# A graph attention layer on one core: edge counts as 12 small accumulating products instead of one product, a mask and a maximum

## The chip, the cores and the metric

The kernel runs on one core of one Trainium2 chip. The metric is the device time of one execution in microseconds (us). TensorE is called PE, VectorE DVE, ScalarE ACT, GpSimd POOL and SyncE SP, as in the profile; PEld is PE's loading of weights (its stationary operand).

## What is computed

One layer of graph attention with one head over 50000 nodes of 256 features and 25000 edges of 128 features, sorted by destination, then a residual sum and a layer norm. The reference, cut to what matters:

```python
h = x @ Wn.T + bn
e = edge_attr @ We.T + be
xj = h[src]
a = leaky_relu(sum((xj + e) * attn, -1), 0.01)
m = segment_max(a, dst, N)
a = exp(a - m[dst])
a = a / (segment_sum(a, dst, N)[dst] + 1e-16)
out = relu(segment_sum(xj * a, dst, N))
result = layernorm(x + out)
```

A node without an edge gets no message, and so no bias `bn` either: the kernel needs to know for every node whether any edge ends at it. The change is in the part that finds this out.

## The kernel before, in words

The nodes are cut into 313 spans of 160 (`SPAN`, index g) for the gathering of edges and into 391 tiles of 128 (index t) for the projection and the norm. A span's edges fit one window of 128 rows.

- **Start, to about 83 us.** DVE and PE compute the edges' terms, POOL fetches index tables, SP and ACT issue transfers.
- **Main loop.** Every engine runs its own copy of a loop over the tiles t (`for t in range(LAST_STEP)` or `range(NT)`), and a table of constants at the top of the file says at which t each piece is done. POOL gathers the source rows of a span into a ring of 64 (`G`, line 723) and, once for 16 tiles, takes the inverse root of their variances (`rstd`, line 752). DVE scores the rows (line 1131), does the softmax of a batch of 16 to 32 spans in small steps, makes for each span a weight matrix `M` (line 1361), adds a projected tile to x (`add_up`, line 1403) and takes its statistics (line 1409). PE aggregates a span (`A` from `G` and `M`, line 1026, 2 products of 160 columns, each recorded as two passes) and projects a tile (`R` from `AT` and `WT`, line 1036, 2 products of 256 columns, also in two passes each). ACT copies `A` to `AT` (line 869), seeds one of four output banks `R` with the bias times the flag of a node that has edges (`seed`, line 878) and applies the norm (line 885). A seed of tile t waits for DVE's `add_up` of tile t-4, so PE can be ahead of DVE by a few tiles only.
- **The flags.** They are made for 12 spans (15 tiles, `MS` and `MT`) at a time, in 27 groups m (`NM`), each a few tiles ahead of its use. A destination's place in its span, 0 to 159, is split into a high part of 10 values (`HS`) and a low part of 16 (`LOW`). In slot 1 of a group's 15 tiles DVE writes one-hot columns of both for the edges of the 12 spans (`hot`, line 1369, two instructions). In slot 3 PE multiplies them (`count_edges`, line 992): 120 columns of `hot_high` as weights by 192 columns of `hot_low` give all 12 x 12 pairs of spans, of which only the 12 pairs of a span with itself are wanted. In slot 5 DVE masks the rest (`counted`, line 1377) and takes the maximum over the 12 candidates (`edges_at`, line 1380). In slot 6 it spreads the result out (`place_edges`, `edges_of`, line 1386), in slot 8 PE makes a table of 128 x 15 of it (`spread_counts`, line 998), and in slot 10 DVE cuts that to 0 or 1 (`mark_nodes`, line 1393), which the seeds read. The first group is done ahead of the loop.

All engines issue their instructions in the order in which they are written. Fallback branches (`Else`) for inputs that do not fit the windows are not run here.

Of the kernel before, what the change touches and what calls it, by code (L numbers as in the profile page):

```python
# [34 lines left out]
BF16 = mybir.dt.bfloat16  # L35
I32 = mybir.dt.int32
ACT = mybir.ActivationFunctionType
AX = mybir.AxisListType

P = 128  # L40
# [56 lines left out]
LOW, MT, MS = 16, 15, 12  # L97
HS, HT = SPAN // LOW, P // LOW
MR_ROWS = MS * HS
NM = (NT + MT - 1) // MT  # L100
HOT_SLOT, COUNT_SLOT, MASKED_SLOT, EDGES_SLOT, SPREAD_SLOT, HAS_SLOT = 1, 3, 5, 6, 8, 10

WT_AT, DWIN_AT, DWIN_BACK_AT, TURN_AT, SRC_AT, PARTS_AT = 6, 10, 24, 8, 9, 11
CHECK_AT, SCORES_AT, FLAG_AT, WEIGHTS_AT, ZERO_FIRST = 18, 21, 20, 2, 4
# [91 lines left out]
def gnn_kernel(nc, x, src, dst, edge, Wn, bn, We, be, attn, out):  # L196
    with ExitStack() as ctx:
        def sb(name, shape, dt=F32):
            return ctx.enter_context(nc.sbuf_tensor(name, shape, dt))
# [28 lines left out]
        own_i = sb("own_i", [P, 1], I32)  # L228
        own_low_i = sb("own_low_i", [P, 1], I32)
        own_f = sb("own_f", [P, 1])  # L230
        own_span = sb("own_span", [P, MS, LOW], BF16)
        own_tile = sb("own_tile", [P, MT], BF16)
        own_high = sb("own_high", [P, HT, LOW], BF16)
        ones_sq = sb("ones_sq", [P, P])
# [76 lines left out]

        G = sb("G", [P, RG, D])
        M = sb("M", [P, MR, SPAN])
        hot_high = sb("hot_high", [P, MS, HS], BF16)
        hot_low = sb("hot_low", [P, MS, LOW], BF16)
        counted = sb("counted", [P, MS, LOW], BF16)
        edges_at = sb("edges_at", [P, LOW], BF16)
        edges_of = sb("edges_of", [P, HT, LOW], BF16)
        has_col = sb("has_col", [P, NM * MT])
        junk = sb("junk", [P, JUNK, D], BF16)  # L320
# [57 lines left out]
        R = [ps(f"R{i}", [P, 512]) for i in range(4)]  # L378
        pS = ps("pS", [P, 512])
        pC = ps("pC", [P, 512])  # L380
        counts, has = pC[0:MR_ROWS, 0:MS * LOW], pC[:, MS * LOW:MS * LOW + MT]

        turning = [pC, A[0]]
        pe_terms = R[1][:, 0:NECH * 2]
# [289 lines left out]
        def _(pool):  # L674
# [12 lines left out]
            pool.wait_ge(s_iota, 1)  # L687
            pool.affine_select(out=ident[:, :], in_=ident[:, :], compare_op=ALU.not_equal, fill=1.0,
                               base=0, pattern=[[-1, P]], channel_multiplier=1).then_inc(s_const, 1)
            pool.memset(own_span[:, :, :], 1.0).then_inc(s_own, 1)  # L690
            pool.memset(own_tile[:, :], 1.0).then_inc(s_own, 1)
            for i, (mask, n, rest) in enumerate(((own_span[:, :, :], HS, [[0, LOW]]), (own_tile[:, :], HT, []))):
                count = (MS, MT)[i]
                pool.wait_ge(s_own, 2 + 2 * i)
                pool.affine_select(out=mask, in_=mask, compare_op=ALU.is_ge, fill=0.0, base=0,
                                   pattern=[[-n, count]] + rest, channel_multiplier=1).then_inc(s_own, 1)
                pool.wait_ge(s_own, 3 + 2 * i)
                pool.affine_select(out=mask, in_=mask, compare_op=ALU.is_ge, fill=0.0, base=n - 1,
                                   pattern=[[n, count]] + rest, channel_multiplier=-1).then_inc(s_own, 1)

            pool.wait_ge(s_rowidx, 1)
            for k in range(TB):
# [211 lines left out]
        def _(pe):  # L914
# [72 lines left out]
            def count_edges(m):  # L987

                pe.wait_ge(s_hot, 2 * (m + 1))
                if m:  # L990
                    pe.wait_ge(s_has, m)
                pe.matmul(counts, hot_high[:, :, :], hot_low[:, :, :], start=True, stop=True,
                          skip_group_check=True).then_inc(s_count, 1)

            def spread_counts(m):

# [41 lines left out]
                mm.then_inc(s_proj, 1)  # L1038

            with pe.If(windows_fit(pe)):  # L1040
                pe.wait_ge(s_own, 6)
                pe.wait_ge(s_WT, 1)
                pe.wait_ge(s_srcidx, 1)
                pe.wait_ge(s_cready, 5)
                mark_banks()
                count_edges(0)
                spread_counts(0)
                turn_scores(0)
                turn_alphas(0)
                for g in range(need(0) + 1):  # L1050
                    aggregate(g)
                for t in range(NT):
                    m, slot = t // MT + 1, t % MT
                    if slot == COUNT_SLOT and m < NM:
                        count_edges(m)
                    if slot == SPREAD_SLOT and m < NM:
                        spread_counts(m)
                    for g in range(need(t) + 1, need(t + 1) + 1):
                        aggregate(g)
                    if t in TURN:  # L1060
                        turn_scores(TURN.index(t))
                    if t in BACK:
                        turn_alphas(BACK.index(t))
                    project(t)
# [38 lines left out]
        def _(dve):  # L1103
# [260 lines left out]
            def hot(m):  # L1364

                if m:
                    dve.wait_ge(s_count, m)
                for i, to, n in ((0, hot_high, HS), (1, hot_low, LOW)):
                    dve.tensor_tensor(to[:, :, :],
                                      part[:, i, m * MS:(m + 1) * MS].unsqueeze(2).broadcast_to([P, MS, n]),  # L1370
                                      iota_bf[:, 0:n].unsqueeze(1).broadcast_to([P, MS, n]), ALU.is_equal)\
                        .then_inc(s_hot, 1)

            def mask_counts(m):

                dve.wait_ge(s_count, m + 1)
                dve.tensor_tensor(counted[0:MR_ROWS, :, :], counts.rearrange("p (a b) -> p a b", b=LOW),
                                  own_span[0:MR_ROWS, :, :], ALU.mult).then_inc(s_masked, 1)
                dve.wait_ge(s_masked, m + 1)
                dve.tensor_reduce(edges_at[0:MR_ROWS, :], counted[0:MR_ROWS, :, :].rearrange("p a b -> p b a"),  # L1380
                                  AX.X, ALU.max).then_inc(s_edges_at, 1)

            def place_edges(m):

                dve.wait_ge(s_edges_at, m + 1)
                dve.tensor_tensor(edges_of[0:MR_ROWS, :, :],
                                  edges_at[0:MR_ROWS, :].unsqueeze(1).broadcast_to([MR_ROWS, HT, LOW]),
                                  own_high[0:MR_ROWS, :, :], ALU.mult).then_inc(s_edges_of, 1)

            def mark_nodes(m):  # L1390
# [55 lines left out]
                    .then_inc(s_offset, 1)  # L1446

            with dve.If(windows_fit(dve)):
                dve.wait_ge(s_own, 6)
                dve.wait_ge(s_parts, 1)  # L1450
                hot(0)
                mask_counts(0)
                place_edges(0)
                mark_nodes(0)
                softmax(0, "masks")
                scores(range(SCORED_BEFORE, SCORED_BEFORE + 4))
                softmax(0, "z", "leaky", "runmax", "segmax", "shifted")
                scores([SCORED_BEFORE + 4])
                softmax(0, "runsum", "segsum", "denom", "recip", "alpha")
                scores([SCORED_BEFORE + 5])  # L1460
                columns(0)
                for g in range(made_to(-1)):
                    weights(g)
                scores(range(SCORED_BEFORE + 6, AHEAD))
                for t in range(LAST_STEP):
                    m, slot = t // MT + 1, t % MT
                    if t in COLUMNS:
                        columns(COLUMNS.index(t))
                    if m < NM:
                        if slot == HOT_SLOT:  # L1470
                            hot(m)
                        if slot == MASKED_SLOT:
                            mask_counts(m)
                        if slot == EDGES_SLOT:
                            place_edges(m)
                        if slot == HAS_SLOT:
                            mark_nodes(m)
                    for g in range(made_to(t - 1), made_to(t)):
                        weights(g)
                    scores(range(scored_to(t - 1), scored_to(t)))  # L1480
                    for steps_of, name in ((MASKS, "masks"), (Z, "z"), (LEAKY, "leaky"), (RUNMAX, "runmax"),
                                           (SEGMAX, "segmax"), (SHIFT, "shifted"), (RUNSUM, "runsum"),
                                           (SEGSUM, "segsum"), (DENOM, "denom"), (RECIP, "recip"),
                                           (ALPHA, "alpha")):
                        if t in steps_of:
                            softmax(steps_of.index(t), name)
                    if 0 <= t - 1 < NT:
                        add_up(t - 1)
                    if t in SUMS_AT:
                        group_sums(SUMS_AT.index(t))  # L1490
                    if t in SQUARE_AT:
                        group_square(SQUARE_AT.index(t))
                    if t in OFFSET_AT:
                        group_offset(OFFSET_AT.index(t))
                    if 0 <= t - 2 < NT:
                        statistics(t - 2)
                    if t in SQUARE_AT:
                        group_variance(SQUARE_AT.index(t))
                    if t - 1 in SQUARE_AT:
                        group_base(SQUARE_AT.index(t - 1))  # L1500
# [114 lines left out]
```

## Time and profile before

| | |
|---|---|
| median of 3 runs | 685.59 us (685.36 to 687.82) |
| profiled execution | 685.43 us |
| its span | 683.7 us |
| PE busy | 595.6 us (87%), 3105 instructions |
| weight loads busy | 521.7 us (76%) |
| DVE busy | 601.7 us (88%), 2538 instructions |
| ACT busy | 513.5 us (75%) |
| POOL busy | 417.2 us (61%) |

The time of an execution is its span and a little around it. An engine's busy time counts the stretches in which an instruction of it is in flight; two instructions that overlap count once. The waits name, for each idle stretch of an engine, the work that ended last before it went on.

### The profile page before, as it was taken

The page shows a single profiled execution, that of the slowest core. Times are in us where ns is not written, and L with a number is a line of the kernel's source. Part 1 is how long each engine was busy: PE and PEld are TensorE (multiplying, and loading weights), DVE is VectorE, ACT ScalarE, POOL GpSimd, SP SyncE. Part 2 cuts the span into 40 slices and gives each one's busy share as a digit, 9 for nine tenths or more (in the row PEclk, how much of TensorE's full clock was granted, in tenths as well). Part 3 has the DMA queues.
Part 4 walks back from the last instruction along what each step waited for, and adds up shares of the span by engine and source line. Part 5 has one row for each costly group of instructions (what it writes and reads, how often), then busy time and mean ns, then how long its engine had stood idle before and what let it go on. Part 6 is the DMA issues. An engine that isn't in the chain of part 4 may idle for free.

```text
span 683.7 us, 12321 instructions
## 1 busy us (share of the span) xinstructions
PE 595.6 (87%) x3105; PEld 521.7 (76%) x3105; DVE 601.7 (88%) x2538; ACT 513.5 (75%) x1164; POOL 417.2 (61%) x370
## 2 busy tenths in 40 slices
PE   1699168989989889899899989999999999999990
PEld 1588167979878778788778878887987888899990
DVE  1599389899999999899899999999999999999871
ACT  3542034578879778689789878988888888899997
POOL 4267677777867857767867787785768670111102
PEclk9999999899999999999999999999999999999996
DMA  8977676156777667577778867776886786665646
GB/s 259 375 250 247 149 237 198 49 172 214 245 209 242 204 193 238 173 229 239 222 212 251 247 208 245 236 231 208 253 251 195 232 241 192 188 209 186 202 158 206
DMA packets 137264, 148.61 MB, mean 217 GB/s; under 512 B 13928, under 2 KB 125695, under 8 KB 137194
## 3 DMA queue, kind: packets, MB, share of 16 engines
q1 hardware_dynamic: 117070, 119.09, 55.2%
q0 software_dynamic: 15536, 26.45, 13.7%
q10 hardware_dynamic: 4588, 2.28, 1.2%
q8 instruction: 27, 0.44, 0.3%
q14 instruction: 43, 0.35, 0.1%
HBM read 111.51 MB, written 56.41 MB: 246 GB/s over the span
## 4 chain that ended last, share of the span: by engine, by line
PE 26%; POOL 25%; DVE 24%; issue 17%; DMA 3%; ACT 3%; SPq 2%; POOLq 0%; ACTq 0%; DVEq 0%
POOL G L723 18%; PE R L1036 17%; PE A L1026 9%; POOL rstd L752 6%; DVE junk L1131 4%; DVE stats L1409 4%; DVE X L1403 4%; DVE M L1361 3%; ACT X L885 2%; DVE X L1118 2%; DVE ea_own L1118 1%; SPq L576 1%; DMA dsw<-ds_table,win_i 1%; DMA X<-in_L_gnn_Wn 1%; DMA c_lin<-c_out 1%
## 5 line engine op out<-in xcount | busy, mean ns | idle before, releaser
L1036 PE MATMUL R<-WT,AT 128*128 128x256 f32 x1564 | 412.2, 390 | 15.4 <-ACT AT L869 13.1
L723 POOL DMA_INDIRECT G<-in_x,srcidx x313 | 328.2, 1049 | 103.8 <-issue 86.4
L1036 PEld LDWEIGHTS R<-WT,AT 128*128 128x128 f32 x1564 | 276.7, 192 | 60.1 <-ACT AT L869 31.8
L885 ACT ACTIVATE X<-X,nmr,rstd 128x256 f32<-128x256 f32 x391 | 227.5, 587 | 11.7 <-DVE nmr L1444 11.4
L878 ACT ACTIVATE R<-bn_all,has_col 128x256 f32<-128x256 f32 x391 | 186.9, 479 | 60.7 <-DVE X L1403 56.8
L1026 PE MATMUL A<-M,G 128*128 128x160 f32 x1252 | 225.1, 303 | 0.7 <-DVE M L1361 0.7
L1026 PEld LDWEIGHTS A<-M,G 128*128 128x128 f32 x1252 | 207.5, 193 | 17.5 <-DVE M L1361 0.8
L1403 DVE SCALAR_TENSOR_TENSOR X<-R,X 128x256 f32<-128x256 f32 x391 | 160.3, 410 | 10.7 <-PE R L1036 10.4
L1409 DVE BATCH_NORM_STATS2 stats<-X 128x6 f32<-128x256 f32 x391 | 161.3, 413 | 0.0
L869 ACT COPY AT<-A 128x320 f32<-128x320 f32 x313 | 128.9, 412 | 33.8 <-PE A L1026 27.8
L752 POOL TENSOR_TENSOR rstd<-var_e,power 128x16 f32<-128x16 f32 (+2 forms) x26 | 74.5, 2866 | 130.6 <-DVE var_e L1438 130.4
L1131 DVE CUSTOM_DVE_ANT_0 junk<-G,u_bc 128x256 bf16<-128x256 f32 x313 | 128.3, 414 | 2.3 <-DMA G<-in_x,srcidx 2.3
L1361 DVE TENSOR_SCALAR M<-iota_f,drel,alpha_col 128x160 f32<-128x160 f32 x313 | 111.5, 357 | 0.1
L949 PEld LDWEIGHTS R<-v_col,X 128*128 128x128 f32 x118 | 29.2, 329 | 5.9 <-ACT X L831 5.9
L949 PE MATMUL R<-v_col,X 128*128 128x1 f32 x118 | 27.9, 329 | 1.9 <-ACT X L831 1.9
L1018 PE MATMUL pS<-ident,alpha 32*128 32x32 f32 (+3 forms) x12 | 3.0, 253 | 29.0 <-DVE alpha L1346 29.0
L831 ACT COPY X<-pC 128x256 f32<-128x256 f32 x20 | 7.5, 373 | 27.7 <-PE pC L942 27.7
L1018 PEld LDWEIGHTS pS<-ident,alpha 32*128 32x128 f32 (+3 forms) x12 | 1.7, 145 | 31.9 <-DVE alpha L1346 31.7
L1444 DVE SCALAR_TENSOR_TENSOR nmr<-sums,rstd 128x16 f32<-128x16 f32 (+2 forms) x26 | 4.5, 174 | 24.0 <-POOL rstd L752 24.0
L1131 DVE DVE_READ_ACCUMULATOR2_ANT score<- 128x1 f32 x313 | 24.4, 78 | 0.0
L861 ACT ACTIVATE w<-shifted 32x128 f32<-32x128 f32 (+3 forms) x12 | 3.6, 303 | 20.2 <-DVE shifted L1326 20.1
L1118 DVE CUSTOM_DVE_ANT_0 X<-X,v_bc 128x128 f32<-128x128 f32 x73 | 16.7, 287 | 0.1
(149 smaller groups left out, 283.5 us busy)
## 6 DMA issues: line engine op xcount, KB each, us to landing
X<-in_x SPq DMA_DIRECT2D x97, 512.0 KB, 5.2
out<-X SPq DMA_DIRECT2D x97, 512.0 KB, 3.4
X<-in_edge_attr SPq DMA_DIRECT2D x21, 320.0 KB, 8.1
ea_own<-in_edge_attr SPq DMA_DIRECT2D x18, 320.0 KB, 7.9
G<-in_x,srcidx POOLq DMA_INDIRECT x313, 3.4
ds_table<-in_dst ACTq DMA_DIRECT2D x1, 1552.0 KB
ds_table<-in_src SPq DMA_DIRECT2D x1, 1552.0 KB
c_table<-c_lin SPq DMA_DIRECT2D x1, 1296.0 KB
```

Source lines behind the costliest of these rows:

```text
L723: pool.indirect_dma_start(G[:, g % RG, :], None, x, bass.IndirectOffsetOnAxis(ap=srcidx[:, g:g + 1], axis=0), bounds_check=N - 1, oob_is_e ...
L752: pool.tensor_tensor(rstd[:, group], var_e[:, group], power[:, 0:n], ALU.pow)\
L869: act.copy(AT[:, :, at:at + SPAN], A[g % 2][:, 0:KC * SPAN].rearrange("p (c n) -> p c n", c=KC))\
L878: act.activation(projected(t), bn_all[:, :], ACT.Copy, scale=has_col[:, t:t + 1])\
L885: act.activation(tile, tile, ACT.Identity, bias=nmr[:, t:t + 1], scale=rstd[:, t:t + 1])\
L949: mm = pe.matmul(pe_terms[:, at:at + 1], turned_edges(c - 1)[:, e * P:(e + 1) * P], v_col[:, :], start=True, stop=True)
L1026: mm = pe.matmul(A[g % 2][:, c * SPAN:(c + 1) * SPAN], G[:, g % RG, c * P:(c + 1) * P], M[:, g % MR, :], start=True, stop=True)
L1036: mm = pe.matmul(projected(t), AT[:, c, at:at + P], WT[:, c, :], start=False, stop=(c == KC - 1), skip_group_check=True)
L1131: dve.tensor_tensor_reduce(out=junk[:, g % JUNK, :], in0=G[:, g % RG, :], in1=u_bc[:, :], scale=1.0, scalar=0.0, op0=ALU.mult, op1=ALU.add ...
L1361: dve.tensor_scalar(M[:, g % MR, :], iota_f[:, :], drel[:, g:g + 1], alpha_col[:, g:g + 1], ALU.is_equal, ALU.mult).then_inc(s_M, 1)
L1403: dve.scalar_tensor_tensor(out=tile, in0=projected(t), scalar=0.0, in1=tile, op0=ALU.max, op1=ALU.add).then_inc(s_y, 1)
L1409: dve.bn_stats(stats[:, t % STATS, :], X[:, t % RX, :]).then_inc(s_stats, 1)
```

## The change

`hot_high` grows from 12 x 10 to 12 x 12 x 10 columns. It is set to zero once, by POOL at the start, and from then on DVE writes only its diagonal: block i of 120 columns holds the 10 one-hot columns of span i at place i and zeros elsewhere. PE then makes 12 products for a group, each with block i (120 columns) as weights and the 16 columns of span i from `hot_low`, all summed into the same 120 x 16 region in PSUM; the zeros keep spans apart. The result is what the maximum gave before, so the mask and the maximum (lines 1377 and 1380), their tiles and the constant mask `own_span` go, and the placing of line 1386 reads the sums in PSUM directly. Its wait is now for the count products. Nothing else is moved: on each engine the remaining instructions keep their order.

```diff
-        own_span = sb("own_span", [P, MS, LOW], BF16)
-        hot_high = sb("hot_high", [P, MS, HS], BF16)
+        hot_high = sb("hot_high", [P, MS, MS, HS], BF16)
-        counted = sb("counted", [P, MS, LOW], BF16)
-        edges_at = sb("edges_at", [P, LOW], BF16)
-        counts, has = pC[0:MR_ROWS, 0:MS * LOW], pC[:, MS * LOW:MS * LOW + MT]
+        counts, has = pC[0:MR_ROWS, 0:LOW], pC[:, MS * LOW:MS * LOW + MT]
...
-            pool.memset(own_span[:, :, :], 1.0).then_inc(s_own, 1)
+            pool.memset(hot_high[:, :, :, :], 0.0).then_inc(s_own, 1)
...
-                pe.matmul(counts, hot_high[:, :, :], hot_low[:, :, :], start=True, stop=True,
-                          skip_group_check=True).then_inc(s_count, 1)
+                for i in range(MS):
+                    mm = pe.matmul(counts, hot_high[:, i, :, :], hot_low[:, i, :], start=(i == 0),
+                                   stop=(i == MS - 1), skip_group_check=True)
+                mm.then_inc(s_count, 1)
...
-                for i, to, n in ((0, hot_high, HS), (1, hot_low, LOW)):
-                    dve.tensor_tensor(to[:, :, :],
+                diagonal = hot_high[:, :, :, :].rearrange("p i j h -> p (i j h)")
+                diagonal = bass.AP(tensor=diagonal.tensor, offset=diagonal.offset,
+                                   ap=[diagonal.ap[0], [(MS + 1) * HS, MS], [1, HS]])
+                for i, to, n in ((0, diagonal, HS), (1, hot_low[:, :, :], LOW)):
+                    dve.tensor_tensor(to,
...
-            def mask_counts(m):
+            def place_edges(m):
                 dve.wait_ge(s_count, m + 1)
-                dve.tensor_tensor(counted[0:MR_ROWS, :, :], counts.rearrange("p (a b) -> p a b", b=LOW),
-                                  own_span[0:MR_ROWS, :, :], ALU.mult).then_inc(s_masked, 1)
-                dve.wait_ge(s_masked, m + 1)
-                dve.tensor_reduce(edges_at[0:MR_ROWS, :], counted[0:MR_ROWS, :, :].rearrange("p a b -> p b a"),
-                                  AX.X, ALU.max).then_inc(s_edges_at, 1)
-
-            def place_edges(m):
-                dve.wait_ge(s_edges_at, m + 1)
                 dve.tensor_tensor(edges_of[0:MR_ROWS, :, :],
-                                  edges_at[0:MR_ROWS, :].unsqueeze(1).broadcast_to([MR_ROWS, HT, LOW]),
+                                  counts.unsqueeze(1).broadcast_to([MR_ROWS, HT, LOW]),
                                   own_high[0:MR_ROWS, :, :], ALU.mult).then_inc(s_edges_of, 1)
...
-                        if slot == MASKED_SLOT:
-                            mask_counts(m)
```

## Rows read from the trace of the kernel before

**Rows 1.** Stretches: us, length, busy (xcount) of PE, PEld, DVE, ACT, POOL; clock, DMA.
```profile
83.00:350.00 267.00, 237.53 (x1226) 207.56 (x1227) 247.53 (x980) 193.13 (x445) 198.96 (x173) 0.97 0.67 206
350.00:550.00 200.00, 193.32 (x1029) 167.69 (x1028) 192.77 (x766) 173.42 (x395) 147.29 (x125) 1.00 0.75 231
590.00:668.00 78.00, 77.83 (x433) 70.48 (x431) 67.98 (x241) 72.81 (x167) 11.19 (x4) 1.00 0.60 187
```

**Rows 2.** Waits, 83 to 350 us: total us, times, longest.
```profile
ACT R L878 <- DVE X L1403: 34.6, 61, 2.6
PEld pS L1018 <- DVE alpha L1346: 29.3, 6, 16.0
...
POOL rstd L752 <- DVE var_e L1438: 18.7, 6, 5.6
PEld R L1036 <- ACT AT L869: 14.3, 28, 1.1
```

**Rows 3.** Waits, 350 to 550 us.
```profile
POOL rstd L752 <- DVE var_e L1438: 18.8, 7, 5.3
PEld R L1036 <- ACT AT L869: 14.5, 34, 0.9
...
DVE nmr L1444 <- POOL rstd L752: 6.8, 9, 1.2
```

**Rows 4.** Stretches, line 1380 (the maximum) alone: DVE busy (xcount).
```profile
83.00:350.00 267.00, 5.51 (x11) 0.97 0.67 206
350.00:550.00 200.00, 4.52 (x9) 1.00 0.75 231
```

**Rows 5.** Stretches, line 992 (the count product) alone: PE and PEld busy (xcount).
```profile
350.00:550.00 200.00, 2.46 (x10) 1.33 (x10) 1.00 0.75 231
590.00:668.00 78.00, 0.98 (x4) 0.53 (x4) 1.00 0.60 187
```

**Rows 6.** DVE's timeline: start us, us, instruction.
```profile
653.17 0.34 DVE L1377 TENSOR_TENSOR counted<-pC,own_span 120x192 bf16<-120x192 f32 x1
653.55 0.51 DVE L1380 TENSOR_REDUCE edges_at<-counted 120x16 bf16<-120x192 bf16 x1
653.96 0.42 DVE L1403 SCALAR_TENSOR_TENSOR X<-R,X 128x256 f32<-128x256 f32 x1
```

**Rows 7.** Groups by form: xcount, busy us, mean ns, idle us before them.
```profile
L1036 PEld LDWEIGHTS R<-WT,AT 128*128 128x128 f32 x1564 | 276.7, 192 | 60.1 <-ACT AT L869 31.8 <-issue 1.7
...
L1377 DVE TENSOR_TENSOR counted<-pC,own_span 120x192 bf16<-120x192 f32 x27 | 9.1, 336 | 0.5 <-PE pC L992 0.5
...
L1369 DVE TENSOR_TENSOR hot_high<-part,iota_bf 128x120 bf16<-128x120 bf16 x27 | 7.1, 264 | 0.2 <-issue 0.2
...
L1386 DVE TENSOR_TENSOR edges_of<-edges_at,own_high 120x128 bf16<-120x128 bf16 x27 | 5.6, 208 | 0.0
...
L992 PEld LDWEIGHTS pC<-hot_low,hot_high 128*120 128x120 bf16 x27 | 3.6, 134 | 2.9 <-DVE hot_low L1369 2.2
```

**Rows 8.** PE's timeline around a spread (line 998).
```profile
657.06 1.03 PE L1036 MATMUL R<-WT,AT 128*128 128x256 f32 x4
657.92 0.17 PE L998 MATMUL pC<-own_tile,edges_of 120*128 120x15 bf16 x1
657.96 1.11 PE L1036 MATMUL R<-WT,AT 128*128 128x256 f32 x4
658.90 0.71 PE L1026 MATMUL A<-M,G 128*128 128x160 f32 x4
```

**Rows 9.** PE's timeline at the program's start.
```profile
60.93 1.02 PE L949 MATMUL R<-v_col,X 128*128 128x1 f32 x4
61.81 0.67 PE L942 MATMUL pC<-ident,X 128*128 128x128 f32 x2
```

**Rows 10.** DVE's timeline behind the first group.
```profile
85.34 0.28 DVE L1308 TENSOR_TENSOR z<-pS,cwin 16x128 f32<-16x128 f32 x1 [9.02 <-DMA cwin<-c_table,win_i]
```

**Rows 11.** POOL's timeline at the start.
```profile
8.94 1.29 POOL L703 DMA_INDIRECT rows_i<-in_dst,row_i  x1 [4.57 <-issue]
```

More of the change, by code:

```diff
@@ L100 @@
 NM = (NT + MT - 1) // MT
-HOT_SLOT, COUNT_SLOT, MASKED_SLOT, EDGES_SLOT, SPREAD_SLOT, HAS_SLOT = 1, 3, 5, 6, 8, 10
+HOT_SLOT, COUNT_SLOT, EDGES_SLOT, SPREAD_SLOT, HAS_SLOT = 1, 3, 6, 8, 10
 WT_AT, DWIN_AT, DWIN_BACK_AT, TURN_AT, SRC_AT, PARTS_AT = 6, 10, 24, 8, 9, 11
@@ L689, in _ @@
                                base=0, pattern=[[-1, P]], channel_multiplier=1).then_inc(s_const, 1)
-            pool.memset(own_span[:, :, :], 1.0).then_inc(s_own, 1)
+            pool.memset(hot_high[:, :, :, :], 0.0).then_inc(s_own, 1)
             pool.memset(own_tile[:, :], 1.0).then_inc(s_own, 1)
[L692 to L699, printed above, removed]
+            pool.wait_ge(s_own, 2)
+            pool.affine_select(out=own_tile[:, :], in_=own_tile[:, :], compare_op=ALU.is_ge, fill=0.0, base=0,
+                               pattern=[[-HT, MT]], channel_multiplier=1).then_inc(s_own, 1)
+            pool.wait_ge(s_own, 3)
+            pool.affine_select(out=own_tile[:, :], in_=own_tile[:, :], compare_op=ALU.is_ge, fill=0.0,
+                               base=HT - 1, pattern=[[HT, MT]], channel_multiplier=-1).then_inc(s_own, 1)
             pool.wait_ge(s_rowidx, 1)
@@ L1040, in _ @@
             with pe.If(windows_fit(pe)):
-                pe.wait_ge(s_own, 6)
+                pe.wait_ge(s_own, 4)
                 pe.wait_ge(s_WT, 1)
@@ L1448, in _ @@
             with dve.If(windows_fit(dve)):
-                dve.wait_ge(s_own, 6)
+                dve.wait_ge(s_own, 4)
                 dve.wait_ge(s_parts, 1)
                 hot(0)
-                mask_counts(0)
                 place_edges(0)
```

## The prediction

> **What bounds the kernel now.** I read the busy times of every engine by stretch first [rows 1]. After the start, the main loop runs from about 83 us to 668 us. From 83 to 350 us VectorE (DVE) is busy 247.53 of 267 us and TensorE (PE) 237.53; from 350 to 550 us both stand near 193 of 200; from 590 to 668 us PE is busy 77.83 of 78 us and DVE only 67.98. Busy shares do not say who leads in the first two stretches, so I read the waits next. From 83 to 350 us ScalarE's seeding of the output banks waits 34.6 us for DVE's add-up, PE waits 14.3 us for ScalarE's copy and 29.3 us for alphas that DVE makes [rows 2]. So work is held back by DVE there, and PE has the spare time. From 350 to 550 us the same pattern holds, with 14.5 us of PE waiting [rows 3]. At the end it turns round: PE is full and DVE has 10 us to spare. **So DVE sets the pace until about 550 us, both share it to 590 us, and PE sets it to the end.** The change gives to DVE and takes from PE, so its value must be worked out for each stretch. The groups of the counting lie so: DVE's maskings are 11 from 83 to 350 us and 9 from 350 to 550 us [rows 4]; PE's count products, which run a few tiles ahead of them, are 10 from 350 to 550 us and 4 after 590 us [rows 5], and of the 27 groups the first runs before 83 us.
>
> **What DVE saves, per group.** The masking and the maximum go. On DVE's timeline the masking starts at 653.17 us and the work behind the maximum at 653.96 us, so the two hold DVE for 0.79 us, their link included [rows 6]. The placing stays, but it now reads float counts in PSUM, not bf16 in SBUF. It takes 208 ns now; the nearest row is the masking itself, which reads the same bank and takes 336 ns for 192 elements [rows 7]. The bounds are no change and 128 ns more, the masking's own time; since the placing has two thirds of its elements, I take about the middle, 265 ns, 0.06 us more. The write of the high one-hot into 12 separated blocks keeps its 120 elements; it takes 264 ns now [rows 7]. I take no change; the bounds are nothing and a doubling, 0.26 us. **The saving is 0.79 - 0.06 = 0.73 us per group.**
>
> **What PE pays, per group.** One product of 192 columns becomes 12 of 16 columns, each with a weight load of its own. What a product costs when its load can't hide behind a long product is to be seen at the 15-column spread: four projection passes run from 657.06 to 657.92 us, 0.86 us, but from the spread at 657.92 us to the next aggregation at 658.90 us it is 0.98 us [rows 8]. So 0.12 us went to the small product and the float load behind it. A float load lasts 192 ns and the bf16 load of 120 columns 134 ns [rows 7], which is 0.06 us less. I take 0.12 - 0.06 = 0.06 us for each of the 11 added pairs, 0.66 us per group; the old product cost the same 0.12 us with the load behind it as the last small one will. The lower bound is 0.04 us, the distance on the timeline from the spread to the product behind it [rows 8], if every load hides. The upper bound is 0.22 us: at the start of the program four float loads with 1-column products behind them take from 60.93 to 61.81 us [rows 9]. Those loads are float and lie before the main loop, while the row of 0.12 us stands where the new products will run, so I stay by 0.06.
> The Trainium skill, "TensorE: Matmul & The Clock Gate", section "LDWEIGHTS (loading the stationary operand)", puts a load at its column count over 1.2, which is 100 ns for 120 columns. An estimate by that page is 1.1 us per group for the 11 added loads in place of my sum's figure. No run here shows such a load by itself; the second case below prices the same mechanism from a row.
>
> **Work that costs nothing.** The first group runs before 83 us; DVE waits 9.02 us for a DMA behind it [rows 10], so neither its saving nor its longer product shows (without that cover some 1 us). On POOL one larger clearing takes the place of a small one and of two mask edits at the start; POOL then sits idle for 4.57 us before its next DMA [rows 11], so some 4 us more would still be covered, and beyond that the first loads of rows would come later by the excess. Queues of DMAs are not touched, no instruction is moved past another, and the placing's wait moves from the maximum to the count product, which PE issued some three tiles earlier.
>
> **The sum.** 83 to 350 us: 11 x 0.73 = 8.0 us. 350 to 550 us: two of the 9 groups (tiles 230 and 245, where the masking lies between the variance and its use, by the slots in the code) fall where DVE then waits for POOL's root anyway, so 7 x 0.73 = 5.1 us. PE's added 10 x 0.66 = 6.6 us fit in its 14.5 us there, leaving 7.9 us, more than the 5.1 that DVE gives. Together 13.1 us. I take a quarter of that off, since a faster DVE reaches POOL's roots earlier: DVE waits 6.8 us for them from 350 to 550 us already, and POOL, whose spare time is 18.7 and 18.8 us in the two stretches [rows 2, 3], is pushed closer to its limit. That leaves 9.8 us. 550 to 590 us: nothing either way. 590 us to the end: 4 x 0.66 = 2.6 us dearer. **Net 9.8 - 2.6 = 7.2 us.** The profiled execution took 685.43 us (1.73 us outside its span), 0.16 us under the median of the runs, so the forecast is **678.2 us**. 0.5%, 3.4 us, is about what a measurement can tell from no change.
>
> **Rivals.**
> *A pair costs 0.12 us*, the float price, because the shorter load brings nothing. Then a group adds 11 x 0.12 = 1.32 us: 5.3 us at the end, half of one group (0.7 us) from 550 to 590 us, 13.2 of 14.5 us in the middle, which leaves 1.3 us to win there, 1.0 after the quarter; with 6.0 us from the first stretch (8.0 less the quarter) the net is 1.0 us, **684.4 us**. For it: the row of 0.12 us; against: the shorter bf16 load.
> *DVE's gain ends in the wait for POOL's root.* If half of the 13.1 us comes back as waits, the net is 6.5 - 2.6 = 3.9 us, **681.5 us**. For it: the waits of [rows 3]; against: POOL still has 37.5 us in all and DVE moves ahead by 13.
> *PE becomes the bound all through, and the kernel is slower.* If a small pair costs 0.22 us, as at the program's start, a group adds 2.4 us. The last four give +9.7 us, 550 to 590 us some +2, the middle 24.2 - 14.5 = +9.7 us, and in the first stretch 26.6 us use up PE's 14.3 us and its 13.3 us of waits for alphas without the longest one of 16.0, so that nothing is won there: +21.4 us, **706.8 us**. The sign turns near 0.13 us per pair, where 4 x 1.4 = 5.6 us at the end and 0.7 us before it stand against 6.0 us of the first stretch and 0.4 us of the middle. For it: it is the only row of tiny products in series. Against it: those products are float, and the row of 0.12 us is from the loop itself.
>
> **Chances.** The forecast 0.60, a pair at 0.12 us 0.18, half the gain lost 0.12, PE as the bound 0.10. Faster by more than 0.5% means under 682.2 us: 0.57 of the first, a fifth of the second (0.04) and half of the third (0.06) make 0.67; slower is the last, 0.10; the rest, 0.23, is no change. The range: if nothing is lost to waits (13.1 us, and 1.5 us in the two masked groups) and pairs cost 0.04 us (1.8 us at the end), the time is 672.6 us, so I put the low end at 672.0; the upper end, 686.5, holds the case of 0.12 us with half of DVE's gain lost besides (4.0 + 0.6 against 6.0 us). Only the slower case, 0.10, and little of the others lie outside.
>
> **What would show it.** Right: the two DVE lines gone, the placing near 265 ns, some 0.7 us between the first small product and the last; DVE's add-up waiting for PE earlier than now; the stretch up to the last gather shorter by about 10 us and the tail after it longer by 2 to 3 us. Wrong: a distance of 0.1 us or more between small products, a one-hot write well over 264 ns, or waits for POOL's root that grow by more than 4 us.

## The result, and the profile after

The changed kernel took 679.64 us (median of 4 runs, 679.07 to 680.48); the kernel before, beside it, 686.50 us (4 runs). The ratio is 0.990, with a 95% interval of 0.988 to 0.993: faster by about 1%. The forecast was 678.2 us. The profiled execution took 680.48 us with a span of 678.7 us, against 683.7 us before.

The forms that the change touches, from the groups of instructions by form (count, busy us, mean ns, idle us before them), kernel after:

```profile
L989 PEld LDWEIGHTS pC<-hot_low,hot_high 128*120 128x120 bf16 x324 | 22.4, 138 | 4.1 <-DVE hot_low L1370 1.3
L989 PE MATMUL pC<-hot_low,hot_high 128*120 128x16 bf16 x324 | 21.6, 199 | 0.5 <-DVE hot_low L1370 0.5
...
L1378 DVE TENSOR_TENSOR edges_of<-pC,own_high 120x128 bf16<-120x128 f32 x27 | 7.3, 271 | 1.5 <-PE pC L989 1.5
L1370 DVE TENSOR_TENSOR hot_high<-part,iota_bf 128x120 bf16<-128x120 bf16 x27 | 7.2, 266 | 0.2 <-issue 0.2
```

There are 324 small products, 27 groups of 12. The mask and the maximum are gone. The placing, now from float counts in PSUM, takes 271 ns (208 before, 265 forecast), and the one-hot write into separated blocks 266 ns (264 before) [rows 7]. On PE a small product takes 199 ns in the mean, and the load of its weights 138 ns.

PE's timeline in the tail, kernel after (start us, us, instruction; records of the same kind in series share a row):

```profile
644.94 1.03 PE L1034 MATMUL R<-WT,AT 128*128 128x256 f32 x4
645.80 0.78 PE L989 MATMUL pC<-hot_low,hot_high 128*120 128x16 bf16 x12
646.43 1.11 PE L1034 MATMUL R<-WT,AT 128*128 128x256 f32 x4
647.38 0.71 PE L1024 MATMUL A<-M,G 128*128 128x160 f32 x4
```

Read it against the spread of [rows 8]. The 12 products span 0.78 us; the last of them takes 0.20 us, so two starts lie (0.78 - 0.20) / 11 = 0.053 us apart. The next aggregation starts at 647.38 us, 1.58 us after the first small product. Around the spread the same distance was 0.98 us, and 0.86 us of it were projection passes. So a group now costs PE 1.58 - 0.86 = 0.72 us where one small product cost 0.12: **0.60 us more per group** (0.66 forecast).

To see where the time went I cut each span at the start of DVE's add-up for tiles 20, 105, 310 and 390, so that stretches of the same work are compared. Lengths in us, from the profiled executions (the kernels of the last five columns are described below):

| stretch | before | after | again | products_only | saving_only | offset_later | combined |
|---|---|---|---|---|---|---|---|
| start to tile 20 | 130.3 | 131.4 | 128.4 | 129.9 | 129.4 | 129.4 | 129.1 |
| of it, from the add-up of tile 0 | 35.1 | 32.4 | 32.2 | 33.7 | 31.5 | 32.2 | 31.6 |
| tiles 20 to 105 | 132.2 | 132.1 | 132.1 | 132.2 | 131.2 | 127.7 | 127.6 |
| tiles 105 to 310 | 300.4 | 292.9 | 293.6 | 298.7 | 292.2 | 286.5 | 286.9 |
| tiles 310 to 390 | 106.0 | 107.7 | 107.7 | 108.5 | 105.3 | 108.2 | 104.2 |
| to the end | 14.7 | 14.7 | 14.7 | 14.7 | 14.7 | 15.8 | 15.8 |

The same stretches in the view of windows (start:end, length, busy us and instructions of PE, PEld, DVE, ACT, POOL; clock, DMA share, GB/s), the kernel before first:

```profile
130.30:262.60 132.30, 120.94 (x639) 106.40 (x639) 126.19 (x506) 105.74 (x242) 98.52 (x83) 0.97 0.67 202
262.60:563.00 300.40, 285.88 (x1516) 247.18 (x1514) 285.47 (x1136) 254.18 (x579) 221.96 (x189) 1.00 0.74 229
563.00:669.00 106.00, 103.29 (x569) 93.03 (x569) 94.00 (x340) 95.71 (x221) 16.04 (x7) 1.00 0.60 187
```

and the kernel after:

```profile
131.40:263.40 132.00, 123.33 (x691) 110.82 (x690) 123.80 (x494) 105.54 (x242) 99.81 (x82) 0.96 0.66 203
263.40:556.40 293.00, 287.19 (x1671) 255.70 (x1671) 277.07 (x1108) 254.51 (x580) 220.68 (x189) 1.00 0.76 234
556.40:664.10 107.70, 106.31 (x627) 96.39 (x625) 91.22 (x331) 96.18 (x221) 16.35 (x7) 1.00 0.59 185
```

DVE's instructions fall by 12, 28 and 9. In the middle its busy time falls by 285.47 - 277.07 = 8.4 us for 14 groups, 0.60 us each, and the stretch shrinks by 7.4 us. In the tail PE's busy time grows by 3.0 us, 5 groups of 0.60, and its idle time shrinks from 2.7 to 1.4 us, so the stretch grows by 1.7 us. Between tiles 20 and 105 DVE has 2.4 us less to do and nothing comes of it. The waits of DVE in that stretch and the next (total us, times, longest), kernel after, say what took its place:

```profile
DVE nmr L1436 <- POOL rstd L748: 4.9, 6, 1.1
DVE X L1395 <- PE R L1034: 2.6, 7, 0.8
...
DVE nmr L1436 <- POOL rstd L748: 14.8, 13, 2.7
DVE junk L1129 <- DMA G<-in_x,srcidx: 0.8, 1, 0.8
```

and those of the kernel before in its own two stretches:

```profile
DVE nmr L1444 <- POOL rstd L752: 5.4, 6, 1.2
...
DVE nmr L1444 <- POOL rstd L752: 12.1, 13, 2.5
DVE junk L1131 <- DMA G<-in_x,srcidx: 2.1, 1, 2.1
```

Up to tile 105 a wait for PE's projection has come in, 2.6 us, as much as DVE had saved. From 105 to 310 the waits for POOL's root grow by 2.7 us. Before also lost 2.1 us once to a gathered row, after 0.8 us. This wait differs between executions of like kernels (0.6 us in products_only, which keeps the mask, and 1.7 us in again), so of the 7.4 us gained there, 1 to 2 us may be such scatter.

Ahead of tile 20 there is a gain that the start hides: from the add-up of tile 0 to that of tile 20 before takes 35.1 us and after 32.4. Of these 2.7 us, 1.6 are shorter waits of DVE for projections, 3.7 us in before, whose clock falls near 117 us, and 2.1 us in after. Products_only and alpha_later_before, which keep the mask, take 33.7 and 33.6 us, so some 1.3 us are the change's.

Where the projection was late, PE's timeline, kernel after (in brackets the idle time in front of an instruction and what ended it):

```profile
198.15 0.24 PE L1016 MATMUL pS<-ident,alpha 24*128 24x24 f32 x1 [1.95 <-DVE alpha L1344]
198.32 1.59 PE L1034 MATMUL R<-WT,AT 128*128 128x256 f32 x4
199.70 1.27 PE L1024 MATMUL A<-M,G 128*128 128x160 f32 x4
200.76 1.77 PE L1034 MATMUL R<-WT,AT 128*128 128x256 f32 x4
202.37 0.71 PE L1024 MATMUL A<-M,G 128*128 128x160 f32 x4
```

and the granted clock around it, view of windows:

```profile
194.00:198.00 4.00, 2.20 (x14) 1.83 (x12) 3.97 (x14) 2.33 (x6) 3.09 (x4) 1.00 0.83 233
198.00:202.00 4.00, 3.85 (x12) 3.37 (x13) 3.80 (x17) 2.28 (x6) 3.09 (x4) 0.61 0.44 143
```

PE stands still for 1.95 us for an alpha of DVE; then the granted clock is 0.61 in the mean of 4 us, most of it at the lower of its two levels (1.2 in place of 2.4 GHz), and a projection takes 1.6 to 1.8 us, not 1.03. DVE's wait of 0.78 us for a projection ends at 202.57 us, behind these. Such stretches stand three times in the loop of after (near 154, 199 and 247 us) and three times in before (near 117, 152 and 244).

### The profile page after: what moved, and what is told of

Its sections match the earlier page's. It is cut to its first block, busy times and chain, and to the rows that moved or that the text cites. A ratio compares the mean times of both kernels' runs of the same rounds, so it can differ in the third digit from the quotient of the medians.

```text
span 678.7 us, 12859 instructions
## 1 busy us (share of the span) xinstructions
PE 601.1 (89%) x3402; PEld 537.6 (79%) x3402; DVE 587.3 (87%) x2484; ACT 514.1 (76%) x1164; POOL 417.2 (61%) x368
## 4 chain that ended last, share of the span: by engine, by line
PE 31%; POOL 23%; DVE 21%; issue 16%; DMA 3%; ACT 2%; SPq 2%; POOLq 0%; ACTq 0%; DVEq 0%
PE R L1034 20%; POOL G L719 17%; PE A L1024 10%; POOL rstd L748 5%; DVE junk L1129 4%; DVE stats L1401 3%; DVE X L1395 3%; DVE M L1359 3%; DVE X L1116 2%; ACT X L881 2%; DVE ea_own L1116 1%; SPq L574 1%; DMA c_lin<-c_out 1%; DMA dsw<-ds_table,win_i 1%; PE pC L989 1%
## 5 line engine op out<-in xcount | busy, mean ns | idle before, releaser
L1395 DVE SCALAR_TENSOR_TENSOR X<-R,X 128x256 f32<-128x256 f32 x391 | 160.0, 409 | 16.2 <-PE R L1034 15.8
L865 ACT COPY AT<-A 128x320 f32<-128x320 f32 x313 | 130.5, 417 | 46.0 <-PE A L1024 34.4
L1129 DVE CUSTOM_DVE_ANT_0 junk<-G,u_bc 128x256 bf16<-128x256 f32 x313 | 127.7, 412 | 1.5 <-DMA G<-in_x,srcidx 1.4
L1436 DVE SCALAR_TENSOR_TENSOR nmr<-sums,rstd 128x16 f32<-128x16 f32 (+2 forms) x26 | 4.5, 175 | 26.5 <-POOL rstd L748 26.5
L989 PEld LDWEIGHTS pC<-hot_low,hot_high 128*120 128x120 bf16 x324 | 22.4, 138 | 4.1 <-DVE hot_low L1370 1.3
L989 PE MATMUL pC<-hot_low,hot_high 128*120 128x16 bf16 x324 | 21.6, 199 | 0.5 <-DVE hot_low L1370 0.5
```

The lines of the kernel that those rows point to most:

```text
L865: act.copy(AT[:, :, at:at + SPAN], A[g % 2][:, 0:KC * SPAN].rearrange("p (c n) -> p c n", c=KC))\
L1129: dve.tensor_tensor_reduce(out=junk[:, g % JUNK, :], in0=G[:, g % RG, :], in1=u_bc[:, :], scale=1.0, scalar=0.0, op0=ALU.mult, op1=ALU.add ...
L1395: dve.scalar_tensor_tensor(out=tile, in0=projected(t), scalar=0.0, in1=tile, op0=ALU.max, op1=ALU.add).then_inc(s_y, 1)
```

## The experiments

Each was timed against the kernel before on the same chip, on four chips in all. That kernel took 685.0 us (17 runs) beside again, products_only, saving_only and pad128; 684.65 us (17) beside alpha_later, alpha_later_before, early4 and all_three; 685.56 us (11) beside early4_pad, later_sooner and offset_later; and 684.84 us (9) beside combined. Between edits on different chips the ratios compare better than the medians.

**again**: the changed kernel, not edited.

> The changed kernel once more, for a second trace and a firmer ratio. Theory: the first trace's small gain between tiles 20 and 100 (0.2 us where 3.7 us were worked out) comes from short stretches of a half clock on PE, which fall differently from run to run; then this trace shows such stretches at other places, and a gain of 1 to 3 us there if fewer of them fall into it. Rival: the gain is structurally absent there (DVE's spare time is taken by waits that appear in every run); then the stretch gains under 0.5 us again. Time 679 to 680.5 us, ratio 0.988 to 0.992.

679.48 us, ratio 0.9929 (0.9905 to 0.9953), span 676.5 us. Column *again* of the table: from tile 20 on it agrees with after to 0.7 us in every stretch, and the 2.2 us between the two spans, and more, are in the start up to tile 20. There DVE's waits for two DMAs (`cwin` and a weight table) were 11.2 and 8.1 us in after, 10.2 and 6.0 in again, 9.0 and 5.9 in before. Up to tile 20 the spans of all kernels that keep the mask lie at 129.9 to 131.4 us, those without it and with no other edit there at 128.4 to 131.4. So the whole change is worth 5 to 7 us, and a us or two of a single span is the start's own scatter. The theory fails and its rival holds: the slow stretches of the clock fall at the same tiles again, and tiles 20 to 105 gain nothing again.

**products_only**: the kernel before with the eleven added products alone, ahead of its own count product; their results are read by nobody.

```diff
+                for i in range(1, MS):
+                    pe.matmul(pC[0:MR_ROWS, 256:256 + LOW], hot_high[:, :, :], hot_low[:, i, :], start=(i == 1),
+                              stop=(i == MS - 1), skip_group_check=True)
```

> The kernel before with 11 more products of 16 columns in front of each count product, into columns that nothing reads; mask and maximum stay. Theory (PE has spare time until about 550 us and pairs cost 0.055 us): 4 groups of 0.6 us at the end, 2.4 us, and up to 1 us in the middle: +2.4 to +3.5 us. Rival (PE is as much the bound as DVE over the whole loop): 26 groups of 0.6 us, +10 to +16 us.

686.67 us, ratio 1.0027 (1.0009 to 1.0046): 1.8 us slower, less than the 2.4 that were expected at least, and 2.5 us longer in the tail (108.5 against 106.0). The products cost nothing between tiles 20 and 310.

**saving_only**: the kernel before without the mask and the maximum, with its one product. It leaves out the choice of a span's own counts, so its flags are wrong.

```diff
-                dve.wait_ge(s_edges_at, m + 1)
+                dve.wait_ge(s_count, m + 1)
...
-                                  edges_at[0:MR_ROWS, :].unsqueeze(1).broadcast_to([MR_ROWS, HT, LOW]),
+                                  counts[:, 0:LOW].unsqueeze(1).broadcast_to([MR_ROWS, HT, LOW]),
...
-                        if slot == MASKED_SLOT:
-                            mask_counts(m)
```

> The kernel before without mask and maximum; the placing reads the first 16 columns of the one big product in PSUM, so the choice of a span's own counts is left out and the flags are wrong. One product per group stays. Theory: DVE gets 0.73 us per group until about 550 us, a part of it lost to the wait for POOL's root: -9 to -11 us, and nothing is lost at the end; with the product's cost alone (+2.4 to +3.5) this adds up to the change's -7. Rival (the two parts hinder each other in the middle, PE's slack being used up): the saving alone is -12 to -15 us, and the sum of both parts is more than 2 us off the change's own.

677.24 us, ratio 0.9896 (0.9873 to 0.9919): 7.8 us faster by medians, 7.1 by the ratio, less than the 9 to 11 of the theory. With products_only's +1.8 that makes 5.3 to 6.0 us, and the change itself gained 4.9 (ratio) to 5.5 us (medians) on this chip: the two parts add up. Stretch by stretch, too: in the tail -0.7 and +2.5 make the +1.7 of after. Between tiles 20 and 105 the saving brought 1.0 us even with no product added.

**pad128**: the changed kernel with 128-column blocks as weights, the last 8 columns zero.

```diff
-        hot_high = sb("hot_high", [P, MS, MS, HS], BF16)
+        hot_high = sb("hot_high", [P, MS, P], BF16)
...
-        counts, has = pC[0:MR_ROWS, 0:LOW], pC[:, MS * LOW:MS * LOW + MT]
+        counts, has = pC[:, 0:LOW], pC[:, MS * LOW:MS * LOW + MT]
...
-                                   ap=[diagonal.ap[0], [(MS + 1) * HS, MS], [1, HS]])
+                                   ap=[diagonal.ap[0], [P + HS, MS], [1, HS]])
```

> The changed kernel with each zero-padded block 128 columns wide, not 120. Theory (a pair's time is its weight load, which for full 128 columns of a 16-bit type is shorter: 98 ns against 134 in the rows): small products start 0.02 to 0.04 us apart instead of 0.055, a group takes 0.2 to 0.35 us less of PE, -0.8 to -1.5 us against the changed kernel. Rival (a pair's time is a floor of issue): the distance stays at 0.055 us and the time within 0.5 us.

676.66 us, ratio 0.9883 (0.9857 to 0.991). That is 2.8 us under again, more than the 0.8 to 1.5 expected; the profiled spans differ by 1.4 us, 1.3 of it in the tail. Its groups by form, and PE's timeline in the tail:

```profile
L989 PE MATMUL pC<-hot_low,hot_high 128*128 128x16 bf16 x324 | 12.2, 170 | 0.8 <-DVE hot_low L1370 0.8
L989 PEld LDWEIGHTS pC<-hot_low,hot_high 128*128 128x128 bf16 x324 | 12.0, 96 | 5.3 <-DVE hot_low L1370 1.7
```

```profile
642.49 0.45 PE L989 MATMUL pC<-hot_low,hot_high 128*128 128x16 bf16 x12
642.79 1.11 PE L1034 MATMUL R<-WT,AT 128*128 128x256 f32 x4
643.74 0.71 PE L1024 MATMUL A<-M,G 128*128 128x160 f32 x4
```

Eight more columns make the load shorter: 96 ns, not 138, and two products lie (0.45 - 0.17) / 11 = 0.025 us apart, not 0.053. From the first of them to the next aggregation it is 1.25 us, not 1.58. The tail is 106.4 us, 1.3 less than again's, where 5 x 0.33 = 1.7 us of PE time went. The Trainium skill, "TensorE: Matmul & The Clock Gate", section "Weight-path perf modes — Fast Weight Load (FWL) and DoubleRow", says that the fast load is on when there are 128 weights and the type is not FP32; the trace agrees, with 138 ns for 120 columns and 96 for 128. So it was already in the trace of before: the spread's 128-column bf16 load took 98 ns there, beside the 134 ns of the count's 120 columns [rows 7]:

```profile
L998 PEld LDWEIGHTS pC<-own_tile,edges_of 120*128 120x128 bf16 x27 | 2.6, 98 | 3.1 <-DVE edges_of L1386 2.1
```

**alpha_later** and **alpha_later_before**: an edit to the steps of the first four softmax batches after the first one, in the changed kernel and in the kernel before. The numbers are tiles from a batch's start, and the start is counted back from the last of them. So DVE's scoring and softmax, alpha included, come one tile sooner, and PE's turning of alpha, the step before the last, stays at its tile: it follows two tiles behind alpha, not one, and PE should meet a finished alpha.

```diff
-BRISK = (1, 2, 2, 3, 3, 4, 5, 6, 6, 7, 7, 8, 9, 10)
+BRISK = (1, 2, 2, 3, 3, 4, 5, 6, 6, 7, 7, 8, 10, 11)
```

> The changed kernel with the first four softmax batches after the first one started one tile earlier and their alphas turned on PE two tiles after DVE makes them, not one (the last two numbers of BRISK, 9 and 10, become 10 and 11). Theory: between tiles 20 and 100 the gain is lost because PE stands still for an alpha (7 us in all), falls to the half clock for 3.4 us behind it, and DVE then waits for PE's projection, which the masking used to cover. With the wait gone those half-clock stretches go too, and tiles 20 to 100 gain 2 to 3 us against the kernel before; total -1.5 to -3 us against the changed kernel. Rival (POOL sets the time there: its gathers and roots are as fast as before in every kernel): the wait goes, but tiles 20 to 100 stay within 0.5 us of before and the total within 1 us of the changed kernel.

> The same two numbers in the kernel before. Theory: DVE sets the pace between tiles 20 and 100 there, and PE's stand-still lies beside DVE's work, so that its removal brings 0 to -1 us. Rival (PE's stand-still is on the path in the kernel before too): -2 us or more.

alpha_later took 677.2 us, ratio 0.9879 (0.9855 to 0.9903); alpha_later_before 684.45 us, 0.9996 (0.9978 to 1.0013). In both the clock keeps its upper level all through the loop. In the kernel before that changes nothing, as expected. In alpha_later DVE's wait for the projection between tiles 20 and 105 is gone as well, and yet that stretch takes 131.9 us, 132.1 before the edit. Its waits there are one row:

```profile
DVE nmr L1436 <- POOL rstd L748: 9.2, 6, 3.6
```

The longest, 3.6 us, is the first root of the run: on POOL it starts at 130.98 us right behind a series of gathers and takes 2.96 us. It stands at the head of the stretch: tiles 20 to 24 take 9.1 us, 6.9 before the edit. From tile 24 to 105 it is 122.8 us, where after takes 125.2 and before 126.0. So the late projections did cost some 2 us there, near the theory, and the first root, behind POOL's gathers, took as much back. What the medians gain against *again* (677.2 to 679.48 us, on another chip) stands in no stretch of the profiled executions, whose spans differ by 0.7 us, and I leave it open.

**later_sooner**: alpha_later, with the first root ahead of four gathers in POOL's order.

```diff
-    return min(NS, max(need(t), 0) + RG, GATHERED_BEFORE + early + 9 * (t + 1 - early) // 10)
+    behind = max(0, min(4, t - 15)) if t <= VAR + 4 else 0
+    return min(NS, max(need(t), 0) + RG, GATHERED_BEFORE + early + 9 * (t + 1 - early) // 10 - behind)
```

> The changed kernel with the later alphas, and POOL's first root put in front of four of its gathers (they follow right behind it). With the alphas alone, DVE waited 3.6 us for that first root, which stood behind 20 gathers. Theory (two things bound tiles 0 to 105 in turn: PE behind its wait for alphas, and POOL's first root): with both gone DVE's saving shows, tiles 10 to 105 take 2 to 3 us less than with the alphas alone and the wait for the first root falls under 1.5 us; total -1.5 to -3 us against the alphas alone (677.2). Rival (POOL's gathers as such set the pace): the gathers put off come late, DVE waits for rows instead, total within 0.7 us of the alphas alone.

678.4 us, ratio 0.9892 (0.9867 to 0.9916): no gain. The root waits of that stretch fell from 9.2 to 6.0 us, the first of them from 3.6 to 0.3, but a wait of DVE for a gathered row, 2.6 us at tile 25, came in. The stretch took 131.1 us. That is the rival's sign: up to there POOL's gathers as such are late, wherever the root stands among them.

**early4**: the changed kernel, with groups 1 to 4 counted at the start of the program and every later group four groups sooner, so that no count falls into the last tiles.

```diff
+                for m in range(1, 1 + EARLY):
+                    count_edges(m)
+                    spread_counts(m)
...
-                    m, slot = t // MT + 1, t % MT
+                    m, slot = t // MT + 1 + EARLY, t % MT
...
```

DVE's loop is changed in the same way.

> The changed kernel with the counting of groups 1 to 4 done at the start, where DVE waits some 9 us for a DMA, and every later group 60 tiles earlier, so that the last 66 tiles hold none. Theory (the end is bound by PE, where a group costs 0.6 us for its 12 products and 0.24 us for the count's and the spread's exposed loads): 4 x 0.84 = 3.4 us less in the last 70 tiles, nothing else moved: -2.5 to -3.5 us against the changed kernel. Rival (the end is bound by ScalarE or the stores, or the start becomes longer by the work put there): within 1 us.

674.52 us, ratio 0.9846 (0.9822 to 0.987), 5.0 us under again by medians, where 2.5 to 3.5 were expected. The tail, view of windows, is 3.3 us shorter than after's:

```profile
553.30:657.70 104.40, 102.99 (x575) 93.61 (x573) 88.29 (x315) 96.31 (x221) 16.54 (x7) 1.00 0.61 191
```

PE's busy time is back at that of before (102.99 against 103.29), so the price of the products in the tail was a matter of place. It also gained 1.2 us between tiles 20 and 105; 0.9 of it are waits of DVE (roots 4.3 us for 4.9, projections 2.3 for 2.6). There was one slow stretch of the clock fewer than in again; why the root came sooner is open.

**early4_pad** and **all_three**: early4 with the 128-column blocks, and with alpha_later besides.

> Four groups counted at the start and blocks of 128 columns together, without the later alphas. Theory (both lower PE's work in the loop; the end is bound by PE): the end is as short as with the four groups alone (104.4 us over the last 80 tiles), and the cheaper products bring 0.3 us for each group in the stretch before it where PE is late: 0 to -2 us against the four groups alone, 672.5 to 674.5 us. Rival (what held back the run with all three parts was not the later alphas but the wider blocks): 675 us or more.

> Blocks of 128 columns, alphas one tile later and four groups at the start together. If the parts are as independent as the theory has it (blocks -2.8 us measured, alphas -1.5 to -3, groups -3 less the 1.3 us that cheaper products already gave at the end): -5.5 to -7.5 us against the changed kernel, 672 to 674 us. If they share one bound: no more than the best of them alone, 676 us.

675.97 us, ratio 0.9858 (0.9831 to 0.9886), and 675.37 us, 0.985 (0.9824 to 0.9875). Neither is better than early4 alone, as the rivals had it. The tail is 104.4 us in all three: with the counts out of it, a shorter count has nothing left to shorten. That fits, but the middle did not gain from the shorter loads either, so the edits seem to share one limit there. The root waits point to it: 28.4 us in all in early4_pad and 32.3 us in all_three, against 26.3 in early4 and 26.5 in after.

**offset_later**: the changed kernel, with DVE's use of the root (line 1436) one tile later, and with it the norm.

```diff
-OFFSET_AT = [t + n + 6 for t, n in VGROUPS]
-LAG = VAR + 7
+OFFSET_AT = [t + n + 7 for t, n in VGROUPS]
+LAG = VAR + 8
```

> The changed kernel with the use of POOL's root one tile later, on DVE and for ScalarE's apply. DVE waited 24 us for roots in 26 groups in total. Theory (from tile 20 to 310 DVE sets the pace, and each of these waits is on the path, up to where PE's own work binds): the waits fall under 8 us in all, and 19 of them stand in that part: -5 to -10 us against the changed kernel; the last tiles, which PE sets, keep their time, and one more tile of lag at the very end adds up to 1 us. Rival (the waits are slack, since PE is as late): within 2 us.

669.23 us, ratio 0.9774 (0.9746 to 0.9801), the largest step of all. Its waits for the whole span:

```profile
DVE X L1395 <- PE R L1034: 18.5, 48, 0.7
...
DVE nmr L1436 <- POOL rstd L748: 8.9, 12, 1.2
```

The wait for the root falls from 26.5 to 8.9 us in total, and the time by some 10 us, 4.4 of them between tiles 20 and 105, the stretch that no other edit had shortened by more than 1.3. There the waits for roots fall from 4.9 to 1.3 us and those for projections from 2.6 to 1.4; the clock still falls three times in the loop. Before has root waits of 5.4 us in this stretch, so most of the 4.4 us is not the saving of the mask coming through, but another one; this edit was not tried on the kernel before. Of DVE's 18.5 us of waits for PE, 15.1 stand in the tail:

```profile
DVE X L1395 <- PE R L1034: 15.1, 38, 0.6
```

From 350 to 550 us PE is busy almost without a pause (view of windows):

```profile
350.00:550.00 200.00, 199.03 (x1174) 180.65 (x1174) 194.70 (x779) 181.15 (x412) 154.77 (x130) 1.00 0.79 243
```

**combined**: offset_later with early4 and pad128.

> The root's use one tile later, four groups at the start and blocks of 128 columns, in one kernel. Theory: with the waits for the root gone PE is full from 350 us on (199 of 200 us busy in that run), so that PE's work counts there as it does at the end: cheaper products give 9 groups of 0.33 us in the middle, and the last 80 tiles take 104.4 us in place of 108.2: -5 to -7 us against the run with the later root alone (669.2), 662 to 664.5 us. Rival (the three parts share one bound, as the later alphas and the four groups did): 667 us or more.

664.09 us (661.72 to 665.43), ratio 0.9689 (0.9665 to 0.9712): 3.1% under the kernel before and the best version here. Against offset_later it gains 5.1 us by medians, 4.0 of them in the tail (104.2 against 108.2 us), as expected. The middle gains nothing (286.9 against 286.5 us), where 9 x 0.33 us were expected, although PE's busy time there falls from 282.0 to 279.2 us. So PE's full share in the row above did not make it the bound: DVE's waits in combined's middle are for roots (6.9 us) and gathered rows (3.8 us), none for PE.

## Why the prediction came out as it did, step by step

**The bound by stretch**: DVE to about 550 us, PE at the end. Borne out at the end by all of PE's edits (products_only +2.5 us, early4 -3.3), and from tile 105 to 310, where saving_only shortened the stretch by 8.2 us. It **missed between tiles 20 and 105**. "DVE sets the pace until about 550 us" counted six groups there at 0.73 us, 3.3 us after the quarter; the stretch went from 132.2 to 132.1 us. I had read that DVE held others back; I had not asked what would be second. Two things were: PE's late projections behind its stand-still for an alpha, whose wait of 2.6 us took the place of DVE's 2.4, and, at the head of the stretch, POOL's gathers with the first root. The runs show each in turn: alpha_later takes the first away and meets the second, later_sooner only turns the second into a wait for rows. That a tile more for the root frees the stretch by 4.4 us is mostly another gain, of waits that the kernel before has too.

**DVE's saving of 0.73 us per group**: met at its own instructions. From start to start, in the mean of the 14 groups between tiles 105 and 310, the mask and the maximum held DVE for 0.79 us and the placing takes 0.07 us more, which leaves 0.72. DVE's busy time fell by 0.60 only. Of the 0.79 us, 0.03 was idle time between the two, which does not count as busy, and the other 0.09 us per group are other instructions that take longer in after, above all the 164 writes of `M` (1.0 us in all from start to start); why they do was not measured.

**PE's price of 0.66 us per group**: 0.60 measured, pairs 0.053 us apart against 0.06 taken from the shortening of the load. The Trainium skill, "TensorE: Matmul & The Clock Gate", section "LDWEIGHTS (loading the stationary operand)", gives 100 ns for 120 columns; here the record of such a load takes 138 ns and two of them with their products lie 0.053 us apart, so the trace does not agree, and the row of the spread was the better guide. With it the case of a pair at 0.12 us (684.4) and that of PE as the bound at 0.22 us (706.8) fall. The row behind the latter [rows 9] was probably taken at the lower level of the clock. The view of before gives 1.00 for that part of the program, but that of products_only gives 0.50 from 58 to 64 us, and four such loads with their products take 1.02 us in both; after's first group of 12, at 73 us, takes 1.37 us, not 0.78.

**The tail, +2.6 us**: +1.7 measured. Five groups, not four, lie between tiles 310 and 390 and add 3.0 us of PE time, but 1.3 us of that went into PE's idle time, which was still 2.7 us: DVE's saving counted there too (saving_only -0.7). "Nothing either way" from 550 to 590 us hid both.

**A quarter lost to POOL's root**, 3.3 us of 13.1: the root waits grew by 2.5 us in all (24.0 to 26.5). The size is near, the view behind it too narrow: I took the wait as something that eats the saving, when the 24 us that stood there already were the larger thing to win: offset_later gains some 10 us on the changed kernel.

**The end point**: 678.2 us forecast, 679.64 and 679.48 measured. Part of that agreement is luck. Two errors stand against each other, 3 us too much between tiles 20 and 105 and about 1 us too much charged to the tail; beside again the change was worth 4.9 to 5.5 us, where 7.2 were forecast; and slow stretches of the clock in before ahead of tile 20, with a wait for a gathered row in its middle, made the profiled gain look larger.

**What stays open**: why the first root came sooner in early4; how much offset_later would gain without the change; why the shorter loads of early4_pad and all_three gave nothing in the middle, beyond that the root waits grew; and what decides whether the clock falls behind a stand-still of PE (next section).

## What to carry to other kernels

When an engine that sets the pace is relieved, find for every stretch what comes second and how far behind it is: a gain ends there, and the second bound may differ from one stretch to the next. A wait of a us or so that recurs on the leading engine for a producer with time to spare can be cheaper to remove, by asking one step later, than the work itself: here that gave some 10 us, the change 5 to 7. Work that must go to the engine that bounds the tail can be moved to where that engine is idle, and in this kernel bf16 weights of the full 128 columns halved what a small product costs PE. A busy share near 100% is no proof of a bound: in the middle of combined PE's work fell and the time did not.

## What the runs showed of the hardware

- A bf16 load of 128 columns is shorter than one of 120: 96 against 138 ns, and in series with 16-column products 0.025 against 0.053 us apart.
- After PE's stand-still of 1.95 us at 198 us the granted clock lay at its lower level for 3.4 us, although PE was busy again (3.85 of 4.00 us). In the kernel before PE stood still for 2.31 us at the same alpha, and the projections behind it ran at 1.13 and 1.03 us, at the upper level. So the length of the stand-still alone does not decide it, and no run here shows what does.
